# Where VectorE evicts the seventh group: between two additions of A11 + A12

### Which function is being tuned?

```python
def reference(x, weight, bias, kk, aa):          # x (1, 8192, 4096), weight (4096, 4096)
    x = x + attn(layernorm(x))                   # batch of one: softmax over one score, msg = q,
                                                 # so attn(v) = v + v
    h = layernorm(x)
    y = h @ (aa * tanh(kk * weight)).T + bias
    return x + y
```

### What does the change do?

The call `evict(6)` moves from behind the drain of the four additions to a place between the second and the third of them.

```diff
         vector.wait_ge(s_base, 7)
         for i in range(4):
+            if i == 2:
+                evict(6)
             add_tile(i, tiles(sA5), quarter(0, 0), quarter(0, 1), ALU.add)
         vector.drain().then_inc(s_sa, 1)
-        evict(6)
         for c in range(NCH):
             wait_normalized(vector, 7, c)
         vector.wait_ge(s_base, 8)
```

### What did one profiled run look like?

One profiled execution on the slowest core, in us unless ns is written; L12 is line 12 of the kernel. 1 busy time (PEld: TensorE's weight loads), 2 busy tenths in 40 slices (PEclk: granted clock), 3 DMA queues, 4 the chain that ended last, 5 costly groups with the idle time before them and its releaser, 6 DMA issues.

```text
span 465.4 us, 7204 instructions; the slowest of 8 cores (461.5 to 465.4 us)
## 1 busy us (share of the span) xinstructions
PE 433.2 (93%) x2240; PEld 208.6 (45%) x2255; DVE 307.6 (66%) x480; ACT 186.1 (40%) x174; POOL 219.9 (47%) x204
## 2 busy tenths in 40 slices
PE   3756789999699999999999999999999999999997
PEld 3633344455244444444444444444444444444444
DVE  3888774857702899898665757575757575758552
ACT  0677765666262423142515151424233333333000
POOL 0333334354530762855647374736464655557500
PEclk9869999999899999999999999999999999999999
DMA  7999999968789969769997979798969797976301
GB/s 201 322 326 337 315 275 316 286 206 271 232 231 224 268 246 252 285 214 302 290 321 225 311 198 310 221 273 253 278 221 272 254 286 227 271 252 227 114 24 69
DMA packets 37622, 116.40 MB, mean 250 GB/s; under 512 B 4944, under 2 KB 5200, under 8 KB 37584
## 3 DMA queue, kind: packets, MB, share of 16 engines
q1 hardware_dynamic: 24624, 84.43, 60.1%
q0 software_dynamic: 5760, 18.88, 14.1%
q10 hardware_dynamic: 7200, 12.62, 7.4%
HBM read 99.14 MB, written 16.78 MB: 249 GB/s over the span
## 4 chain that ended last, share of the span: by engine, by line
PE 73%; DMA 10%; DVE 5%; SPq 4%; DVEq 3%; issue 2%; POOL 1%; ACT 1%; POOLq 0%; ACTq 0%
PE acc L812 60%; PE acc L790 12%; DMA wr<-wpieces 10%; SPq L315 4%; DVE stats L471 2%; DVEq L558 1%; DVE early L541 1%; ACT early L663 1%; SPq L322 1%; DVEq L570 1%; DVE late L531 0%; DVEq L597 0%; POOL early L358 0%; DVE parts L584 0%; PE acc L755 0%
## 5 line engine op out<-in xcount | busy, mean ns | idle before, releaser
L721 ACT ACTIVATE late<-wr,consts_sb 128x1024 bf16<-128x1024 f32 x48 | 53.1, 1143 | 94.7 <-DMA wr<-wpieces 39.0
L721 ACT ACTIVATE early<-wr,consts_sb 128x1024 bf16<-128x1024 f32 x48 | 53.4, 1143 | 88.0 <-DMA wr<-wpieces 46.1
L812 PE MATMUL acc<-h2T,late 128*128 128x512 bf16 (+1 forms) x400 | 85.0, 371 | 0.5 <-DVE late L562 0.5
L812 PE MATMUL acc<-h2T,early 128*128 128x512 bf16 x384 | 84.8, 379 | 0.0
L790 PE MATMUL acc<-early,h2T 128*128 128x512 bf16 x249 | 61.0, 391 | 11.4 <-ACT early L663 6.7
L412 POOL TENSOR_TENSOR late<-late,early 128x512 f32<-128x512 f32 x24 | 35.8, 1491 | 51.0 <-DMA late<-xt 45.8
L412 POOL TENSOR_TENSOR early<-early 128x512 f32<-128x512 f32 x24 | 34.4, 1434 | 52.3 <-DMA early<-xt 40.1
L812 PEld LDWEIGHTS acc<-h2T,late 128*128 128x128 bf16 x400 | 39.0, 98 | 44.8 <-issue 1.0
L812 PEld LDWEIGHTS acc<-h2T,early 128*128 128x128 bf16 x384 | 37.6, 98 | 45.3
L790 PE MATMUL acc<-late,h2T 128*128 128x512 bf16 x248 | 56.3, 379 | 0.4
L575 DVE SCALAR_TENSOR_TENSOR early<-acc,early 128x512 f32<-128x512 f32 x48 | 33.2, 692 | 34.7 <-PE acc L812 30.9
(11 more groups left out here) (67 smaller groups left out, 432.6 us busy)
## 6 DMA issues: line engine op xcount, KB each, us to landing
wr<-wpieces SPq DMA_DIRECT2D x128, 512.0 KB, 8.6
early<-x SPq DMA_DIRECT2D x18, 512.0 KB, 14.3
early<-xt POOLq DMA_DIRECT2D x24, 256.0 KB, 6.6
late<-xt POOLq DMA_DIRECT2D x24, 256.0 KB, 6.9
yt<-early ACTq DMA_DIRECT2D x24, 256.0 KB, 5.1
yt<-late ACTq DMA_DIRECT2D x23, 256.0 KB, 6.1
y<-late POOLq DMA_DIRECT2D x16, 256.0 KB, 4.4
early<-x SPq DMA_DIRECT2D x12, 256.0 KB, 15.1
```

The lines of the kernel that those rows point to most:

```text
L721: scalar.activation(slot[b, j % 2][:, k * PW:(k + 1) * PW], wr[w % RING][:, :], AF.Tanh, bias=0.0, scale=kk[:, :]).then_inc(s_wt, 1)
L812: mm = tensor.matmul(acc[bank][:, 128 * cols.start:128 * cols.stop], slot[b, j % 2][:, k * 128:(k + 1) * 128], a[:, cols, k * 128:(k + 1) ...
```

### What were the times without the change?

| what | value |
|---|---|
| median of 3 runs (range) | 466.23 us (465.82 to 467.61) |
| the profiled execution: time, span of its slowest core | 466.94 us, 465.4 us (core 4) |
| spans of all cores | 461.5 to 465.4 us |
| busy on core 4: TensorE, VectorE, GpSimd, ScalarE | 93%, 66%, 47%, 40% |
| chain that ended last: L812, L790, DMA of the weight pieces | 60%, 12%, 10% |
| TensorE's waits on core 4 from 172 us to the end | 0.5 us, once |
| granted TensorE clock from 121 to 127 us: core 4, core 0 | 0.72, 1.00 |
| DMA share on core 4: 100 to 117, 121 to 127, 127 to 133, 133 to 172 us | 0.64, 0.90, 0.69, 0.93 |

### Faster or slower?

New time over old: 1.0044, so close to no change.

| | median of 8 runs (range) | ratio to before, 95% interval |
|---|---|---|
| before | 465.98 us (465.37 to 467.64) | |
| after | 467.91 us (467.31 to 469.84) | 1.0044 (1.0024 to 1.0064) |

A forecast was written before the change was run, and what follows sets the result against it. The prediction took TensorE, idling for the eviction, to bound the kernel, with VectorE's weight sums setting the final gain: 466.2 - 2.8 = 463.4 us, range 461.4 to 465.6. The 1.7 us for the clock was not counted.

The forecast's parts named there:

- TensorE resumes some 2.5 us earlier: At the seventh group's eviction on core 4: it can start at about 117.9 us, not 120.44, so TensorE idles about 1.5 us.
- A shorter stop should keep the clock up, worth 1.7 us: The 16 matmuls after TensorE's idling: 5.30 us on core 4, 3.61 on core 0; a possible second gain, not counted.
- VectorE's chain, which holds the end, will move about as far as the eviction, 2.5 to 3 us: VectorE's sums of weights: the same eviction releases their transfers and activations, so the gain at the end is 2.5 to 3 us.
- the 2.8 us of the forecast: The whole kernel: the gain subtracted from 466.2 us to reach 463.4 us.
- The chain's length: VectorE's weight sums, from 160.57 us on: VectorE was called nearly always busy; no change of length was priced.
- The strongest way to the other side: Weights held by transfer rate alone, delayed by earlier stores; TensorE waits it out near 200 us: 466.5 us, no separate chance.

### Why was the prediction wrong?

The main cause: VectorE's chain of weight sums sets the end, and the move of the eviction did not bring it forward. The chain runs from the first sum, which waits for the sixth tanh of the weights of round 0 (the first of the twelve rounds of products), to the first subtraction behind the fourth sum; TensorE's last matmul ends some 290 us behind that subtraction, before (289.9) and after (290.3, means of the cores). The move brought the start of the chain 0.4 us forward where TensorE gained about 4, and made the chain 1.0 us longer. Its first subtraction came 59.3 us behind the first of the four additions of A11 + A12 that the diff splits, against 58.7 before (means). TensorE waited its gain out, most of it for this chain (4.1 us in the product stage against 0.9, means), and the kernel took 1.9 us more.

- *TensorE resumes some 2.5 us earlier.* Right. On core 4 it idled 1.24 us for the eviction, against 4.03; counted from the first addition it resumed 2.6 us earlier.
- *A shorter stop should keep the clock up, worth 1.7 us, but this part is not counted, because the core that had it gave it back.* Right on both. On seven of eight cores the 16 matmuls behind the eviction took 3.61 us, as on core 0 before, against 5.30 on core 4 before. On core 4 TensorE's waits in the product stage rose from 0.5 to 5.1 us, and that took back the 4.3 us that it had gained.
- *VectorE's chain, which holds the end, will move about as far as the eviction, 2.5 to 3 us.* That it holds the end was right; on six of the eight cores TensorE already waited for it before. That it moves along is the step that failed. The sixth tanh came 44.4 us behind the first addition, against 44.8. I reasoned that the requests move earlier. The first two of the round did, by 4 us, but their transfers did not, because GpSimd's reloads of the residual moved as well and met them: in the 8 us from 16 us behind the first addition on, the weights got 1.14 MB and GpSimd's queue 0.85 MB, against 1.93 and 0.26 MB before (core 4). The first tanh of round 0 then came later (31.0 us against 25.2, means), and with it, through the ring of four buffers, the request for the sixth piece (37.6 against 30.3). With the reloads held until the first stage's last tanh, and nothing else changed, the kernel after took 464.08 us, 0.9924 of before; the kernel before with the same edit took 0.9981. So the move is worth 0.57%, 2.7 us, once the transfers are in order (roughly 0.3 to 0.8%, since the two were measured on two chips). That is about the 2.8 us of the forecast, which the kernel as it stands could not collect.
- *The chain's length was not in the sum.* That was the second miss, and by the means it decides the sign: 0.4 us won at the start, 1.0 us lost in length. From its first sum to its first subtraction VectorE took 13.6 us against 12.6. The late weights also delay ScalarE's copies of the rows that GpSimd's residual needs (they stand behind the fourth tanh), and GpSimd then works beside VectorE's sums. With the row copies ahead of the weights and GpSimd's next stores held, the stretch took 9.6 us and the kernel after 0.9933 of before; how much of that the eviction's place adds was not tried. With the row copies early but the stores not held, the stretch was 9.6 us too, but the sixth tanh came 3.6 us later, and the time stayed at 1.0018.
- *The strongest way to the other side: the transfers hold the weights, the stores delay them, and TensorE waits it all out, 466.5 us.* That is what happened, only that the reloads and not the stores were in the way, and with GpSimd's overlap on top. I gave too little weight to my own evidence. Core 0 before, where the clock had stayed up, ended no earlier counted from where it resumed (464.1 - 118.26 = 345.8 us) than core 4, where it had fallen (465.4 - 121.28 = 344.1 us).

The Trainium skill, on the page "DMA: Bandwidth & Descriptors", section "Issuing engines are not separate DMA queues", says that transfers started by different engines run on the same 16 DMA engines and interleave. The trace agrees, with 50.2% and 44.3% of the engines' time for the two queues. By this sentence the requests' new order should have been read from the profile first; I did not.

What stays open is the size of the last 0.9 us. TensorE's last matmul ended 1.0 us later in the mean of the cores, counted from the first addition (349.6 against 348.6 us), but the median time rose by 1.9. On cores 2, 3 and 5 TensorE also waited 1.4 to 2.1 us for ScalarE's first row copies, which stand behind the last tanh of the first stage; before, no core did. On core 3, the slowest of the profiled execution, the wait for the fourth sum of the next round was 2.2 us, the longest such wait of the eight cores, and the granted clock was low behind it. TensorE's row there, and the window from 203 to 209 us (busy times of the engines, then the granted clock, DMA share and GB/s):

```profile
203.03 5.30 PE L813 MATMUL acc<-h2T,late 128*128 128x512 bf16 x16 [2.21 <-DVE late L562]
```

```profile
203.00:209.00 6.00, 5.97 (x20) 2.37 (x21) 5.37 (x7) 3.27 (x4) 1.00 (x1) 0.72 0.89 283
```

That cost this core 1.7 us more (5.30 against 3.61 for the 16 matmuls). Whether it is so in every run was not tried.

### What carries over to other kernels?

When an engine is taken off its wait, look for the second chain that ends within the gain: here TensorE already waited 0.5 us for it on the slowest core, and a 4 us gain met it at once. An earlier release also releases every transfer behind it; ask which of them then shares the DMA engines with the one that the second chain needs, and hold back what nobody is waiting for. Price the chain by its start and its length, since work that moves on another engine can lengthen it.

### What did the runs show of the hardware that I had not expected?

GpSimd's multiplications and additions beside VectorE slow both. A sum of two 128x2048 bf16 tiles took 1.2 us with GpSimd idle and up to 2.3 us beside it; GpSimd's 128x512 f32 operations went from 1.26 to 2.26 us (L412) and 2.08 us (L416). Over the stretch of four sums and three evictions that was 4.0 us (13.6 us in the kernel after, 9.6 with GpSimd's work out of the way). The Trainium skill, "SBUF — State Buffer", section "Who interferes with whom", states that a VectorE instruction with two inputs in SBUF contends with a GpSimd instruction that reads SBUF; the trace agrees in kind, by the numbers above.

Two stores of 256 KB, sent some 16 us earlier by GpSimd, went with weights that came 3.6 us later (48.0 against 44.4 us for the sixth tanh); with the stores held the weights came at 43.5 us.
